# Attention tiles on TensorE: another order of the products, and a corner mask product over 128 rows

### Which function is being tuned?

```python
log_f = log_sigmoid(fg);  log_f_cum = cumsum of log_f with a leading 0        # 16 batches, 256 rows, 16 heads of 32
log_D = where(lower triangle, log_f_cum[t] - log_f_cum[s], -inf) + ig
D     = exp(log_D - max(log_D))
C     = (q @ k.T) / sqrt(32) * D
Cn    = C / (max(abs(C.sum(-1)), exp(-max_log_D)) + 1e-6)
h     = Cn @ v                      # then normalised over each head, scaled
x     = x + tanh(g_xattn) * h
x     = x + tanh(g_ffn) * moe(layernorm(x))
```

### What was edited?

The score products of a tile move from between the third and the fourth decay to the head of the step; the gathered state moves from behind the third decay to ahead of it; third decay, fourth decay and back then follow one another. The corner mask product contracts over all 128 rows of the identity and of the mask instead of the last 32. The mask is zero in the other rows.

```diff
@@ decay
-                lo = P - 32
-                nc.tensor.matmul(out[:, :].rearrange("p (a t) -> p a t", t=P)[:, :, SPARE:P], g.identb[lo:P, :], g.corner[lo:P, :, :],
+                nc.tensor.matmul(out[:, :].rearrange("p (a t) -> p a t", t=P)[:, :, SPARE:P], g.identb[:, :], g.corner[:, :, :],
                                  start=False, stop=True, skip_group_check=True).then_inc(filled, 1)
@@ step
                 if r >= 1:
+                    queries(i, r)
                     ring_free(use(OUT))
                     values(i, r - 1, bank(r, OUT))
+                if r % 2 == 1:
+                    gather_state(i, r)
                 for k in range(2):
                     ring_free(use(last2(r) + k))
                     decay(i, r, 2 + k, bank(r, last2(r) + k))
-                    if k == 0:
-                        if r % 2 == 1:
-                            gather_state(i, r)
-                        if r > 0:
-                            queries(i, r)
                 if r >= 1:
                     back(i, r - 1, use(OUT))
```

### What does the profiler show before the change?

The page is one execution under the profiler, slowest core; times in us unless marked ns, Lnnn a source line. Parts: engine busy times, 40 slices in busy tenths (PEclk is TensorE's granted clock), DMA queues, the critical chain, the costliest instruction groups (busy, mean ns, idle before and its releaser), DMA issues.

```text
span 756.4 us, 19407 instructions
## 1 busy us (share of the span) xinstructions
PE 685.8 (91%) x7408; PEld 598.6 (79%) x7408; DVE 507.3 (67%) x1008; ACT 396.2 (52%) x834; POOL 391.5 (52%) x592
## 2 busy tenths in 40 slices
PE   0977998899889977999999999999999999999993
PEld 0644777777677766888899988999999999999992
DVE  3967588888877889663377894434666766767640
ACT  0554676776666765444443232223666666566651
POOL 2510687888888866221024251143256667576544
PEclk9989899999999999999999999999999999999997
DMA  9975554555355603867522213325588979878854
GB/s 303 320 254 157 180 180 128 165 167 181 128 144 177 200 31 141 297 231 278 204 80 77 91 56 112 98 59 179 187 240 217 244 230 237 261 224 236 239 128 55
DMA packets 90217, 134.62 MB, mean 178 GB/s; under 512 B 16704, under 2 KB 43840, under 8 KB 90144
## 3 DMA queue, kind: packets, MB, share of 16 engines
q1 hardware_dynamic: 74000, 107.09, 43.2%
q0 software_dynamic: 7168, 17.04, 11.5%
q10 hardware_dynamic: 8976, 9.50, 4.0%
HBM read 92.06 MB, written 33.95 MB: 167 GB/s over the span
## 4 chain that ended last, share of the span: by engine, by line
PE 69%; DVE 8%; ACT 4%; DMA 3%; issue 3%; POOL 2%; SPq 0%; ACTq 0%; POOLq 0%; DVEq 0%
PE psH L1310 31%; PE psY L1330 16%; PE psQ L719 4%; PE ring L736 4%; PE psO L766 3%; PE ring L704 3%; PE ring L730 2%; ACT dec L811 2%; DVE dec L892 2%; PE psT L1290 2%; DMA out<-ystage,sidx 2%; PE psR L1357 1%; DMA xT<-over13l 1%; ACT sq L835 1%; PE psT L1365 1%
## 5 line engine op out<-in xcount | busy, mean ns | idle before, releaser
L1310 PE MATMUL psH<-xh,w13h 128*128 128x256 f32 (+1 forms) x768 | 220.4, 287 | 0.8 <-issue 0.8
L1310 PE MATMUL psH<-xh,w13l 128*128 128x256 f32 (+1 forms) x768 | 215.2, 280 | 0.0
L1310 PE MATMUL psH<-xl,w13h 128*128 128x256 f32 (+1 forms) x768 | 214.8, 280 | 0.0
L1801 POOL TENSOR_TENSOR hl<-sg,hh 128x256 fp32r<-128x256 f32 (+1 forms) x96 | 78.8, 833 | 179.7 <-ACT hh L1433 179.2
L1310 PEld LDWEIGHTS psH<-xh,w13h 128*128 128x128 f32 (+1 forms) x768 | 137.7, 179 | 8.8 <-issue 7.9
L1310 PEld LDWEIGHTS psH<-xl,w13h 128*128 128x128 f32 (+1 forms) x768 | 138.0, 180 | 0.8
L1310 PEld LDWEIGHTS psH<-xh,w13l 128*128 128x128 f32 (+1 forms) x768 | 137.7, 179 | 0.0
L1564 DVE TENSOR_TENSOR sg<-sg,psH 128x256 f32<-128x256 f32 (+1 forms) x96 | 40.0, 416 | 96.4 <-ACT sg L1428 96.3
L892 DVE SCALAR_TENSOR_TENSOR dec<-psQ,dec 128x512 f32<-128x512 f32 x128 | 79.5, 682 | 36.2 <-PE psQ L719 33.3
L1428 ACT ACTIVATE sg<-psH 128x256 f32<-128x256 f32 (+1 forms) x96 | 36.4, 379 | 127.5 <-PE psH L1310 126.9
L811 ACT ACTIVATE dec<-ring 128x512 f32<-128x512 f32 x128 | 71.2, 596 | 19.1 <-PE ring L707 18.6
(11 more groups left out here) (230 smaller groups left out, 1365.6 us busy)
## 6 DMA issues: line engine op xcount, KB each, us to landing
raw<-w13T SPq DMA_DIRECT2D x64, 352.0 KB, 4.7
gcT<-ctxT ACTq DMA_DIRECT2D x8, 1024.0 KB, 8.5
kT<-ctxT SPq DMA_DIRECT2D x16, 512.0 KB, 4.3
ctxs<-ctx SPq DMA_DIRECT2D x16, 512.0 KB, 3.8
xn<-xnorm SPq DMA_DIRECT2D x16, 512.0 KB, 4.2
out<-xres SPq DMA_DIRECT2D x16, 512.0 KB, 4.9
raw<-w2T SPq DMA_DIRECT2D x16, 512.0 KB, 4.1
xres<-x SPq DMA_DIRECT2D x7, 1024.0 KB, 10.4
```

Of the source, the lines that this page charges most:

```text
L1310: last = nc.tensor.matmul(psH[m][0:n, v, :], w[wp][:, c, col:col + n], x[xp][:, c, :], start=(c == 0 and k == 0), stop=(c == DC - 1 and k ...
L1801: nc.gpsimd.tensor_tensor(hs[u.p][1][0:n, m, :], sg[0:n, m, :], hs[u.p][0][0:n, m, :].bitcast(F32), ALU.subtract).then_inc(hl_ready, 1)
```

### How long did it take before?

| what | before |
|---|---|
| median of 3 runs | 760.97 us |
| profiled execution, its time | 758.18 us |
| its span | 756.4 us |
| TensorE (PE) busy | 685.8 us, 91% |
| VectorE (DVE) busy | 507.3 us, 67% |
| ScalarE (ACT) busy | 396.2 us, 52% |
| GpSimd (POOL) busy | 391.5 us, 52% |
| score products (L719), first to last | 73.6 to 272.8 us |
| TensorE busy, 120 to 200 us | 71.82 of 80 us |
| VectorE busy, 120 to 200 us | 70.70 of 80 us |

### What was expected?

TensorE and VectorE were taken as near their limit, the loop through two ring banks deciding the waits; 14.6 + 2 - 4 - 8 - 1 gave 3 to 4 us, 3 kept: 758.0 us, range 753.0 to 763.0.

### Did it help?

The edit saved 1.2% of the run time.

The kernel after takes 752.1 us (median of 4 runs, 748.74 to 752.93) against 760.97 us before, the median of its three fast runs (a fourth, slow one took 971.88 us and is left out); the ratio is 0.9883, 95% interval 0.9848 to 0.9919, so it is 1.2% faster, about 8.9 us. The profiled execution of after took 748.74 us, with a span of 747.0 us (before 756.4).

What follows compares the result with a forecast made beforehand.

Steps and rivals of the forecast that it cites:

- the corner product: Corner mask product on TensorE: its 181 ns stay unchanged over 128 rows, but lost overlap with the scores costs perhaps 1 us.
- the wait ahead of the values: TensorE ahead of the values products, until an exponential frees a bank: 0.46 us a tile, 14.6 us over 32 tiles, goes.
- earlier scores: Scores no longer stand behind the gathered state, so VectorE weighs earlier: 2 us gained, mostly in tiles with gates.
- The wait of the fourth decay for the output copy: Even tiles: only the third decay covers the output copy, leaving 0.26 us in each of 16 tiles, 4 us lost.
- The wait in odd tiles: Output copy, state copy and two exponentials in series before the last weighing: about 0.5 us in 16 tiles, 8 us lost.
- The way to a slower kernel: Odd tiles: series from scores through copies and exponentials to weighing becomes the period, costing 1 us, about 766 us; slower 0.22.

### Why was the prediction right in direction and wrong in size?

The forecast was 758.0 us, 3 us faster, in a range of 753.0 to 763.0; measured were 752.1 us and 8.9 us. The main cause of the outcome has two parts. With a corner product of the same 128 rows as its neighbours, TensorE goes from a decay to the next 128-row product in 0.26 us instead of 0.44 us. And in the new order, with the scores ahead of the values products and the state gathered earlier, these products no longer wait for the weighing and for ScalarE's exponential, so that the saved time becomes speed. Neither suffices: the corner alone gave 1.9 us (757.99 against 759.93 us, ratio 0.9980), the order alone 4.9 us (ratio 0.9935), both 8.9 us (ratio 0.9883). The intervals of the times alone would allow that the two merely add up. The profiles, one of each kernel, show that they do more. From the scores of tile 2 to those of tile 28, 26 of the 32 tiles, the time shrinks by 1.9 us with the corner, by 4.1 us with the order, and by 7.8 us with both. An early pair of plain tiles (an even and an odd one in which VectorE makes no gates) takes 12.06 us before, 11.94 and 12.12 us with one part each, and 11.75 us with both.

- **The step that failed: the corner product.** The prediction kept it at its 181 ns and charged 1 us for the lost overlap with the scores. Its duration did stay (176 ns), but a product's duration is not what it costs, and ahead of the scores nothing was lost: from a decay to the scores it is 0.33 us in both kernels. The cost lay between the products, and in the trace before it could be read from the starts: the 128-row product behind a 32-row corner started 0.12 us later and the corner itself 0.32 us behind the decay, though scores with 32 rows started together with it. On top of the new order the corner is worth 3.7 us in the 26 tiles (159.43 to 155.71) and 4.0 us between the times (8.9 less 4.9), instead of -1 us. With the corner over 64 rows a decay still took 0.44 us, so the change of shape costs and not the small number of rows. The Trainium skill, "TensorEngine Tiling (Array Packing)", section "Tiling Modes", says that changing the tiling mode, not just the tile, drains TensorE; the trace agrees, with 0.18 us for going there and back. By that rule alone the step would have had the right sign.
- **The order was sized rightly in total, in part by luck.** Without the corner's term the sum was 14.6 us for the wait ahead of the values, 2 us for earlier scores, less 4 us in even and 8 us in odd tiles: 4.6 us, and the order alone gave 4.9 us. The wait ahead of the values (13.3 us in 150 us before) is gone; the 11.4 us from which it was worked out left out 3.0 us in which the same products waited for VectorE. The wait of the fourth decay for the output copy was forecast at 0.26 us in an even tile; it is 0.28 us with the order alone and 0.38 us with both. The wait in odd tiles was forecast at 0.5 us; with the order alone it was 0.57 us for the state copy and in some tiles a smaller one for the weighing. What that cost more, the tiles with gates gave: 7.09 and 6.74 us fell to 6.20 us each, and the four tiles 6 to 10 around them hold 2.2 of the 4.1 us that the order alone took off the 26 tiles. An early plain pair gained nothing from it (12.06 to 12.12 us).
- **Who was waited for was only half right.** The prediction read the wait ahead of the values as one for the exponential that frees a bank. In the early plain tiles the fourth weighing ended with it: the values start 0.10 to 0.11 us behind the weighing with the corner over 32 rows and with the one over 128. Late, ScalarE's run of state copy, exponentials and square stands there: with the corner over 128 rows in the old order a late pair stayed at 12.06 us even when half of the weighing was left out. It did not spoil the forecast of the order, which takes the scores out from behind both, but it is why the corner alone brings so little: it took 13.5 us off TensorE's busy time in the 26 tiles, and 10.8 us reappeared as wait ahead of the values (13.3 to 24.1 us in 150 us).
- **The two moves of the order do different work.** With the corner over 128 rows, moving the scores alone made the 26 tiles 3.3 us shorter (161.61 to 158.32), 2.4 us of it in the four tiles around the gates, and left an early plain pair at 12.00 us (11.94 before the move). Gathering the state earlier as well, so that its copy starts earlier, made them another 2.6 us shorter and that pair 11.75 us.
- **The way to a slower kernel** was that in odd tiles the series of output copy, state copy, exponentials and weighing becomes the period and costs 1 us instead of 0.5. In size that came true: in the odd tile of the early and of a late plain pair of the kernel after TensorE waits 0.67 us for the state copy and 0.23 to 0.32 us for the weighing. There the corner over 128 rows bought nothing: from an odd tile to the next even one takes 5.92 us early and 5.83 us late with the order alone, 5.93 and 5.83 us with both. The kernel is faster all the same, since part of this wait only fills time that the corner freed, and since from a plain even tile to the next odd one takes 5.82 us with both instead of 6.20 us.

Not settled: how much of the 1.6 us between the two spans outside the 26 tiles belongs to the change, since the granted clock differs there between the profiled runs; and what the earlier gather is worth without the moved scores, for which there is no run.

### What carries over to other kernels?

A small product of another row count between full ones costs what the starts of its neighbours show, not its own duration: give it the neighbours' shape, or put it beside products of its own. Where two chains end together ahead of a wait, shortening one of them only lengthens the wait; a reorder that takes the wait off the path makes the shortening count, so the two are to be tried together. And a wait that the profile puts down to one engine is checked against the other engine's end before it is taken for the cause.

### What did the runs show of the hardware?

A change of shape on TensorE cost more than the corner product's own step: 0.18 us, where among equals the next product starts 0.03 us behind the corner. The Trainium skill, "TensorE: Matmul & The Clock Gate", section "Why this matters for your kernels", says that a lone matmul with 32 rows takes the time of one with 128; the trace agrees for the product itself, 181 and 176 ns, and shows that the step around it does not stay the same.

The granted clock at the head of the attention stage varies between executions. TensorE stands still for 3.3 us ahead of the first scores in both kernels. Stretches of before (us, busy time and count by engine, then granted clock, DMA share, GB/s):

```profile
74.00:78.00 4.00, 3.98 (x50) 3.00 (x47) 1.27 (x4) 1.28 (x3) 3.46 (x10) 0.50 0.32 86
78.00:82.00 4.00, 3.89 (x49) 2.57 (x47) 1.70 (x3) 2.31 (x5) 2.64 (x3) 0.50 0.75 272
82.00:86.00 4.00, 4.00 (x87) 3.34 (x85) 1.57 (x3) 2.89 (x8) 2.02 (x2) 0.85 0.73 193
```

and of after:

```profile
74.00:78.00 4.00, 3.53 (x48) 3.03 (x48) 1.23 (x3) 1.09 (x2) 3.16 (x11) 0.57 0.27 73
78.00:82.00 4.00, 2.97 (x79) 2.62 (x83) 2.63 (x6) 2.17 (x4) 3.17 (x3) 1.00 0.78 266
82.00:86.00 4.00, 2.93 (x72) 2.54 (x61) 2.10 (x5) 3.41 (x9) 2.02 (x2) 1.00 0.61 169
```

The clock falls to its lower level (0.50, 1.2 GHz) after the idle stretch; before it is back at the upper one (1.00, 2.4 GHz) only in the course of the stretch from 82 us, in after from 78 us, although before TensorE had been busy for 3.98 and 3.89 of 4 us in the two stretches ahead. With the new order alone it was still 0.58 between 82 and 86 us. In steps of 2 us, the first one wholly at the upper level begins at 78 us in after and at 82 to 86 us in the seven other kernels, with either corner and in either order. So the length of this low stretch is no effect of the change that these runs could show, and the first tiles of a single profile are no place to compare two kernels.
